# Full attention as one program with its norm, and rows of maxima carried by transfers

### What does this kernel compute?

```python
def _L0_attn_b_ref(X, Wq, Wk, Wv, Wpost):   # 16 heads of 64, in 4 groups
    Q = (X @ Wq).reshape(n, s, NUM_GROUPS, HEADS_PER_GROUP, KEY_WIDTH)
    K = (X @ Wk).reshape(n, s, NUM_GROUPS, KEY_WIDTH)
    V = (X @ Wv).reshape(n, s, NUM_GROUPS, VALUE_WIDTH)
    scale = 1.0 / math.sqrt(KEY_WIDTH)
    raw = jnp.einsum('bsgwe,btge->bstgw', Q, K * scale)
    attn = jax.nn.softmax(raw, axis=2)
    A = jnp.einsum('bstgw,btge->bsgwe', attn, V).reshape(n, s, NUM_HEADS * VALUE_WIDTH)
    P = A @ Wpost
    return X + P
...
x = x + _L0_attn_b_ref(_layernorm(x, axis=-1), L0_attn_b_Wq, L0_attn_b_Wk, L0_attn_b_Wv, L0_attn_b_Wpost)
```

### What does the change do?

Norm, residual and heads become one program. The transposes of `y`, the first group's keys and the first looks are woven together by chunks of 512 tokens. The first block's looks go over keys in the outer loop and queries in the inner one, and the first 24 looks alternate between `psM` and the upper half of `psS`. The negated maxima are turned by VectorE in blocks of 32 by 32, written to DRAM by four transfers, and read back by one transfer that gives each partition the whole row; the transposes on TensorE and the copies on ScalarE are gone. The residual is added on GpSimd alone.

```diff
-        with ExitStack() as ctx_y:
-            y = Space(nc, ctx_y, "by").sb("y", [P, NT, D])
-            norm_phase(nc, "bn", g.x, y, g, (yT, None, None, 0), loads=loads, loaded=loaded)
-            add_phase(nc, "bx", g.x, y)
-        b_heads_phase(nc, g, HeadSems(sem_maker(nc, "bk")), yT, wk, wv, wq, wp)
-
-
-def b_heads_phase(nc, g, k, yT, wk, wv, wq, wp):
+        b_heads_phase(nc, g, HeadSems(sem_maker(nc, "bk")), yT, wk, wv, wq, wp, loads, loaded)
+
+
+def b_heads_phase(nc, g, k, yT, wk, wv, wq, wp, loads, loaded):
...
-        nm = m.sb("nm", [P, 2, 4, 2])
+        nm = m.sb("nm", [P, 2, 32])
+        nmT = m.sb("nmT", [P, 2, 32])
...
+        kept = nc.dram_tensor("b_kept_rows", [2, 8, 4, 32], F32, kind="Internal").ap()
...
+        def row_wait(eng, j):
+
+            eng.wait_ge(k.row_in[j % 2], 16 * (j // 2 + 1))
+
+        def chunk_and_queries(n):
+
+            j, i = divmod(n, KEYS)
+            a, b = divmod(i, 4)
+            return (a, b) if j == 0 else (b, a)
+
+        def looked_at(n):
+
+            return psS[:, 2:4] if n < LEAD and n % 2 else psM[:]
+
+        @block.sync
+        def _(sp):
+            for place, source in loads:
+                sp.dma_start(place, source).then_inc(loaded, 16)
+            sp.wait_ge(loaded, 16 * len(loads))
+            for j in range(BLOCKS):
+                sp.wait_ge(k.turned, j + 1)
+                if j > 1:
+                    row_wait(sp, j - 2)
+                for b in range(4):
+                    sp.dma_start(kept[j % 2, :, b, :], nmT[32 * b:32 * b + 8, j % 2, :]).then_inc(k.row_out, 16)
+                sp.wait_ge(k.row_out, 64 * (j + 1))
+                if j > 1:
+                    wait(sp, k.filled_act, fills_by(KEYS * (j - 1) - 2))
+                    wait(sp, k.filled_dve, fills_by(KEYS * (j - 1) - 1))
+                sp.dma_start(row[:, j % 2], kept[j % 2].rearrange("(h q) b i -> h (q b i)", h=2).partition_broadcast(P))\
+                  .then_inc(k.row_in[j % 2], 16)
...
+            for c in range(NC):
+                cut = slice(4 * c, 4 * c + 4)
+                pool.wait_ge(n_.normed, c + 1 + base)
+                pool.tensor_tensor(g.x[:, cut, :], g.x[:, cut, :], y[:, cut, :], ALU.add).then_inc(k.y_joined, 1)
...
+            def turn_y(c):
+
+                pe.wait_ge(n_.normed, c + 1 + base)
+                wait(pe, n_.evacuated, c - 1, base_T)
+                for j in range(4):
+                    last = pe.transpose(psS[:, c % 2, j * P:(j + 1) * P], y[:, 4 * c + j, :], g.ident[:])
+                last.then_inc(n_.transposed, 1)
+
+            def first_keys(c):
+
+                pe.wait_ge(n_.evacuated, c + 1 + base_T)
+                wait(pe, k.kr_kept, c)
+                keys_of(0, c, psO[:])
+
             def values(t):
 
                 i = t // 2
-                pe.wait_ge(k.kr_kept, i % 4 + 1)
                 if t % 2 == 0:
-                    wait(pe, k.v_kept, i - 3)
-                pe.matmul(psS[:, i % 4, (t % 2) * 2 * P:(t % 2 + 1) * 2 * P], yT[:, t * P:(t + 1) * P], wv[:],
+                    wait(pe, k.v_kept, i - 1)
+                pe.matmul(psS[:, i % 2, (t % 2) * 2 * P:(t % 2 + 1) * 2 * P], yT[:, t * P:(t + 1) * P], wv[:],
                           start=t % 2 == 0, stop=True, skip_group_check=True).then_inc(k.v_done, 1)
 
             def queries(j):
 
-                wait(pe, k.qr_kept, min(j, 1))
-                wait(pe, k.row_kept, 2 * (j - 1))
+                wait(pe, k.qr_kept, j)
+                wait(pe, k.added, j - 3)
                 if chunk_of(j - 3):
                     gr, c = chunk_of(j - 3)
                     pe.wait_ge(k.kr_kept, 4 * gr + c + 1)
...
             def look(n):
 
-                j, i = divmod(n, KEYS)
-                q, c = divmod(i, 4)
+                j = n // KEYS
+                c, q = chunk_and_queries(n)
                 pe.wait_ge(k.qr_kept, j + 1)
                 pe.wait_ge(k.kr_kept, 4 * (group(j) + 1) if group(j) else c + 1)
-                wait(pe, k.topped, n)
+                wait(pe, k.topped, n if n > LEAD else n - 1)
                 for h in range(2):
-                    last = pe.matmul(psM[:, h, :], qr[half[h], j % 3, q * P:(q + 1) * P],
+                    last = pe.matmul(looked_at(n)[:, h, :], qr[half[h], j % 3, q * P:(q + 1) * P],
                                      kr[half[h], group(j) % 2, c * BANK:(c + 1) * BANK], start=True, stop=True)
                 last.then_inc(k.looked, 1)
...
-            def spread(j, h):
-
-                if h == 0:
-                    pe.wait_ge(k.negated, j + 1)
-                    pe.wait_ge(k.qr_kept, min(j + 2, BLOCKS))
-                    wait(pe, k.added, j - 1)
-                else:
-                    pe.wait_ge(k.row_kept, 2 * j + 1)
-                for i in range(4):
-                    last = pe.transpose(psW[:, i * P:(i + 1) * P], nm[:, j % 2, i, h:h + 1].broadcast_to([P, P]), g.ident[:])
-                last.then_inc(k.turned, 1)
-
-            for c in range(NC):
-                keys_of(0, c, psS[:, c, :])
+            turn_y(0)
+            pe.wait_ge(loaded, 16 * len(loads))
+            first_keys(0)
             queries(0)
-            pe.wait_ge(k.zeroed, 1)
+            turn_y(1)
+            first_keys(1)
+            pe.wait_ge(k.zeroed, 2)
...
+                if d in (-12, -11):
+                    turn_y(d + 14)
...
+                if -10 <= d < -2:
+                    values(2 * d + 20)
...
-                if dl in (5, 6) and exists(j + 1):
-                    spread(j + 1, dl - 5)
                 if dl == 7 and chunk_of(j):
                     gr, c = chunk_of(j)
-                    pe.wait_ge(k.row_kept, 2 * j + 4)
+                    pe.wait_ge(k.added, j)
                     keys_of(gr, c, psW[:])
...
             def top(n):
 
-                j, i = divmod(n, KEYS)
-                q, c = divmod(i, 4)
+                j = n // KEYS
+                c, q = chunk_and_queries(n)
                 dve.wait_ge(k.looked, n + 1)
-                if i == 0:
+                if n % KEYS == 0:
                     wait(dve, k.negated, j - 1)
-                dve.tensor_reduce(mx[:, j % 2, q, :, c], psM[:], axis=AX.X, op=ALU.max).then_inc(k.topped, 1)
+                dve.tensor_reduce(mx[:, j % 2, q, :, c], looked_at(n), axis=AX.X, op=ALU.max).then_inc(k.topped, 1)
 
             def negate(j):
 
                 dve.wait_ge(k.topped, (j + 1) * KEYS)
-                wait(dve, k.turned, 2 * (j - 1))
-                dve.tensor_reduce(nm[:, j % 2], mx[:, j % 2], axis=AX.X, op=ALU.max, negate=True)\
-                   .then_inc(k.negated, 1)
+                wait(dve, k.turned, j - 1)
+                dve.tensor_reduce(nm[:, j % 2, 0:8].rearrange("p (h q) -> p q h", h=2), mx[:, j % 2], axis=AX.X,
+                                  op=ALU.max, negate=True).then_inc(k.negated, 1)
+
+            def turn(j):
+                if j == 0:
+                    dve.wait_ge(k.zeroed, 2)
+                dve.wait_ge(k.negated, j + 1)
+                wait(dve, k.row_out, 64 * (j - 1))
+                dve.transpose(nmT[:, j % 2, :], nm[:, j % 2, :]).then_inc(k.turned, 1)
...
+                dve.wait_ge(k.y_joined, c + 1)
...
-            def keep_row(j, h):
-                act.wait_ge(k.turned, 2 * j + h + 1)
-                wait(act, k.filled_act, fills_by(KEYS * (j - 1) - 2) if j > 1 else 0)
-                wait(act, k.filled_dve, fills_by(KEYS * (j - 1) - 1) if j > 1 else 0)
-                act.copy(row[:, j % 2, h, :], psW[:]).then_inc(k.row_kept, 1)
-
             def fill(n):
 
                 j = n // KEYS
-                act.wait_ge(k.row_kept, 2 * j + 2)
-                if n < 2:
+                row_wait(act, j)
+                if n == 0:
                     act.wait_ge(k.v_kept, NT // 2)
+                if n == 1:
+                    act.wait_ge(k.topped, LEAD)
                 wait(act, k.exped, n - 1)
                 act.copy(psS[:, 2 * (n % 2):2 * (n % 2) + 2, :], row[:, j % 2]).then_inc(k.filled_act, 1)
...
+            square(0)
+            square(1)
+            square(2)
+            keep_yT(0)
+            square(3)
+            keys_of(0, 0, psO[:])
             queries(0)
+            for c in range(1, NC):
+                keep_yT(c)
+                keys_of(0, c, psO[:])
```

More of the change, by code:

```diff
@@ L1520, in __init__ @@
     def __init__(self, sem):
+        self.y_joined = sem("y_joined")
         self.zeroed = sem("zeroed")
@@ L1533, in __init__ @@
         self.turned = sem("turned")
-        self.row_kept = sem("row_kept")
+        self.row_out = sem("row_out")
+        self.row_in = [sem("row_in0"), sem("row_in1")]
         self.scored = sem("scored")
@@ L1595, in attention_b @@
         loaded = m.sem("loaded")
-        with ExitStack() as ctx_y:
-            y = Space(nc, ctx_y, "by").sb("y", [P, NT, D])
-            norm_phase(nc, "bn", g.x, y, g, (yT, None, None, 0), loads=loads, loaded=loaded)
-            add_phase(nc, "bx", g.x, y)
```

(100 more changed lines are left out.)

### Where does the old version spend its time?

How to read it: one execution, slowest core, us unless ns; L and a number is a source line. 1 busy time by engine, 2 the same in 40 slices (tenths; PEclk the granted TensorE clock), 3 DMA queues, 4 the chain that set the end, 5 groups by cost and what they waited for, 6 DMA issues and landing times. The chain is left out here.

```text
span 2494.2 us, 45962 instructions
## 1 busy us (share of the span) xinstructions
PE 2207.2 (88%) x16472; PEld 1167.6 (47%) x16472; DVE 1898.8 (76%) x2676; ACT 1727.3 (69%) x3665; POOL 1597.8 (64%) x990
## 2 busy tenths in 40 slices
PE   3687579988967999999999999999999958898797
PEld 1463248746843333333333333333333314686487
DVE  6777877796766777787877877778788649778776
ACT  2682588698734777777777777777777748877885
POOL 3000572293213998999989999899999978425722
PEclk9888789999977999999999999999999979999999
DMA  2100102002000000000000000000000000110020
GB/s 72 44 4 1 29 22 64 15 2 53 19 24 1 1 1 1 1 1 1 1 1 1 1 1 1 1 1 1 1 1 1 1 19 11 44 42 15 21 50 18
DMA packets 35526, 36.38 MB, mean 15 GB/s; under 512 B 12948, under 2 KB 24360, under 8 KB 35304
## 3 DMA queue, kind: packets, MB, share of 16 engines
q1 hardware_dynamic: 35304, 33.45, 5.5%
HBM read 12.99 MB, written 1.05 MB: 6 GB/s over the span
## 5 line engine op out<-in xcount | busy, mean ns | idle before, releaser
L1659 POOL TENSOR_TENSOR bh_acc<-bh_acc,bh_pt 128x1024 f32<-128x1024 f32 x448 | 1059.2, 2364 | 106.7 <-ACT bh_pt L1894 50.5
L1796 DVE TENSOR_REDUCE bh_mx<-bh_psM 128x2 f32<-128x1024 f32 x512 | 622.2, 1215 | 249.6 <-PE bh_psM L1692 249.6
L1894 ACT ACTIVATE bh_pt<-bh_psS 128x1024 f32<-128x1024 f32 x512 | 496.9, 1022 | 275.7 <-PE bh_psS L1707 274.8
L1719 PE MATMUL bh_psO<-bh_pt,bh_v 128*64 128x512 f32 x2048 | 495.7, 605 | 0.0
L1707 PE MATMUL bh_psS<-bh_qT,bh_kT 64*128 64x512 f32 x2048 | 484.2, 591 | 1.4 <-ACT bh_psS L1882 1.4
L1882 ACT COPY bh_psS<-bh_row 128x1024 f32<-128x1024 f32 x321 | 324.9, 1030 | 0.0
L1692 PE MATMUL bh_psM<-bh_kr,bh_qr 64*128 64x512 f32 x1024 | 268.1, 518 | 20.9 <-DVE bh_mx L1796 16.5
L1707 PEld LDWEIGHTS bh_psS<-bh_qT,bh_kT 64*128 64x128 f32 x2048 | 193.8, 186 | 142.3 <-issue 94.7
L1829 DVE COPY bh_psS<-bh_row 128x1024 f32<-128x1024 f32 x191 | 232.7, 1219 | 30.1 <-ACT bh_pt L1894 30.0
L1692 PEld LDWEIGHTS bh_psM<-bh_kr,bh_qr 64*128 64x128 f32 x1024 | 105.0, 186 | 307.0 <-issue 302.4
L1719 PEld LDWEIGHTS bh_psO<-bh_pt,bh_v 128*64 128x64 f32 x2048 | 124.3, 136 | 221.4 <-issue 203.0
(11 more groups left out here) (309 smaller groups left out, 4073.4 us busy)
## 6 DMA issues: line engine op xcount, KB each, us to landing
f0l_rot<-f_V SPq DMA_DIRECT2D x64, 128.0 KB, 2.4
f1l_rot<-f_V SPq DMA_DIRECT2D x64, 128.0 KB, 2.4
f_wqkv<-in_wqkv SPq DMA_DIRECT2D x4, 768.0 KB, 4.3
g_tab<-in_tables SPq DMA_DIRECT2D x1, 2048.0 KB, 9.3
f_w<-in_w SPq DMA_DIRECT2D x4, 341.0 KB
a_v<-a_v SPq DMA_DIRECT2D x8, 144.0 KB, 2.7
f_fwo<-in_fwo SPq DMA_DIRECT2D x4, 256.0 KB
out_x<-g_x SPq DMA_DIRECT2D x1, 1024.0 KB, 5.1
```

The source lines that it names most:

```text
L1659: pool.tensor_tensor(acc[:, j % 2], acc[:, j % 2], pt[:, n % RING], ALU.add).then_inc(k.summed, 1)
L1719: last = pe.matmul(psO[half[h], :], v[:, kt, gr * B_HD:(gr + 1) * B_HD], pt[:, n % RING, h, :], start=kt == 0, stop=kt == KEYS - 1)
L1796: dve.tensor_reduce(mx[:, j % 2, q, :, c], psM[:], axis=AX.X, op=ALU.max).then_inc(k.topped, 1)
L1894: act.activation(pt[:, n % RING], psS[:, 2 * (n % 2):2 * (n % 2) + 2, :], ACT.Exp).then_inc(k.exped, 1)
```

### What were the times without the change?

| what | value |
|---|---|
| time, median of 3 runs | 2492.56 us (2492.36 to 2495.14) |
| profiled execution | 2495.97 us, span 2494.2 us |
| TensorE busy | 2207.2 us, 88% of the span |
| VectorE busy | 1898.8 us, 76% |
| ScalarE busy | 1727.3 us, 69% |
| GpSimd busy | 1597.8 us, 64% |
| sum of probabilities (line 1659) | x448, 2364 ns each, GpSimd |
| row maximum (line 1796) | x512, 1215 ns each, VectorE |
| exponential (line 1894) | x512, 1022 ns each, ScalarE |
| transfers on the page | 128 KB in 2.4 us, 2048 KB in 9.3 us, median from issue to landing |

### Faster or slower?

New time over old: 0.9736, so faster.

The changed kernel takes 2427.1 us (median of 4 runs, 2424.45 to 2430.86) against 2493.85 us for the kernel before: a ratio of 0.9736 with a 95% interval of 0.9721 to 0.9751, or about 66.8 us less. The profiled execution took 2430.86 us with a span of 2429.1 us.

What follows compares the result with a forecast made beforehand. The prediction took TensorE, busy 399.1 us of a 400 us stretch, to set the pace once the heads run. Gains of 36 + 11 + 10 = 57 us from 2493.85 us gave 2435 us, range 2420 to 2456.

Steps and rivals of the forecast that it cites:

- 36 us from TensorE's transposes: Steady stream of blocks: taking two groups of four transposes off TensorE saves 1.16 us a block, 36 us over 31 blocks.
- 11 us from an earlier first look: Start of the heads: with one program the first look begins near 721 instead of 732.53, 11 us earlier.
- 10 us from shorter first looks: Looks before the first score: two pairs of banks bring 52.5 us to about 42 us, 10 us less.
- new block of 37.9 us: Steady blocks: after losing the transposes a block takes about 37.9 us, still above GpSimd's 35.4 us.
- GpSimd's 35.4 us: Steady blocks: the time GpSimd alone would need for a block, about 35.4 us, against the block's 39.0 us before.
- estimated at 7 to 9 us: Row of maxima through DRAM: two transfers in sequence take 7 to 9 us, hidden within some 18.8 us.
- The failed step: Looks before the first score: two pairs approach TensorE's 36 us busy, plus turns and woven keys, about 42 us.
- the first two terms: Steady blocks without TensorE's transposes, 36 us, and the first look beginning earlier with one program, 11 us.
- the third: Looks before the first score: two pairs of banks shorten this stretch by 10 us.

### Why was the prediction right in the steady part and on the transfers, and too small at the start?

The time before was 2493.85 us and the time after is 2427.1 us; the forecast was 2435 us, made of 36 us from TensorE's transposes, 11 us from an earlier first look and 10 us from shorter first looks (the stretch from the first look to the first score). The traces give 33.7, 9.9 and 23.2 us, which but for rounding are the 66.7 us by which stage b, from the first copy into yT to the last addition to x, got shorter.

- **The steady part: TensorE was the limit, and the transposes were its cost.** This is half of the gain and was shown both ways. With the eight transposes a block put back on TensorE, nobody reading their result, stage b took 33.9 us longer and the kernel 2456.44 us; with two ScalarE copies a block put back instead, stage b took the same time and the kernel 2424.89 us. Each group of four held TensorE for 0.58 us, two groups to a block, and the additions to x that close the blocks moved together from 38.6 to 37.5 us, or from 39.7 to 38.5: over the first 28 of these distances from 39.07 to 37.91 us on average, by the 1.16 us of the two holds. (The forecast's new block of 37.9 us is 37.8 by its own terms, 39.0 less 1.16.)
- **A small part of the 36 us was lost at the end.** The forecast let all 31 blocks gain. The last two do not: they took 34.8 and 29.2 us before and take 34.9 and 30.2 us now. The looks run ahead and have ended there, and GpSimd is busy 33.04 of 34.9 us in the last block but one, as it was 32.94 of 34.8 before; in the last block TensorE waits 7.3 us for GpSimd's sums, in both kernels. A microsecond less of TensorE buys nothing there. That GpSimd sets the pace at the end is read from the traces; no run changed its work. The forecast compared GpSimd's 35.4 us with the average block and not with the lighter last ones.
- **The transfers stayed hidden, as forecast.** The way of a row of maxima through DRAM was estimated at 7 to 9 us. It took 5.8 us, and the row was wanted some 17 us after it was sent.
- **The earlier first look: 11 us forecast, 9.9 measured, but not from merging alone.** With norm and residual run as separate programs again, stage b took 6.2 us longer and the kernel 2431.98 us, and the first look began 14.1 us after the first copy into yT, 6.9 us more than in the changed kernel. The other 3.0 us go with starting the looks after the first chunk of keys, a part that no run undid alone.
- **The shorter first looks were mis-sized: 10 us forecast, 23.2 measured.** Before, one pair of banks passed to and fro: TensorE filled it with a look's products, VectorE took their maxima, and each waited for the other. The failed step took TensorE's 36.0 us busy in that stretch of 52.5 us as the floor that two pairs would approach, and added the transposes and keys woven in, 42 us in all. But those 36.0 us were counted at a granted clock of 0.62, that is, mostly at the lower of the two levels, 1.2 and 2.4 GHz. With two pairs the stretch took 29.4 us: the clock was 1.00 and TensorE had 25.85 us of work there, with 98 matrix operations recorded where there were 92; VectorE, busy 27.36 of the 29.4 us, set the pace. With one pair of banks put back and the rest of the new start kept, the stretch was 52.4 us again, the clock 0.65, and the kernel 2448.46 us. So the second pair is the whole of this gain. It acts twice: it ends the taking of turns, in which a look cost 1.91 us while the clock was high, and it keeps TensorE fed, whereas with one pair a look grew to 2.20 us once the clock had fallen. 24 looks of 1.91 us would be 45.8 us, so by estimate some 16 of the 23 us are the turns and some 7 the clock; no run separated the two.

The time came out 8 us below the forecast. It lay within the stated range because that range reached 15 us below 2435 us, and because the first two terms, some 3 us too large together, took back part of the 13 us that the third lacked; nothing in the forecast's working stood for those 13 us, so that much of the closeness is luck.

The Trainium skill's page "TensorE: Matmul & The Clock Gate" (section "A second HAM failure mode: psum-queue depth-cycling") tells of a kernel whose short TensorE pauses between groups, as it cycled through PSUM banks, made the clock swing between its two levels. This case's traces agree: with one pair, where TensorE paused at each look, the clock swung (in the kernel before it was 0.95 from 755.3 to 766.8 us and 0.50 from there to 785.0) and came to 0.62 and 0.65 over the looks; with two it was 1.00 and 0.95.

The main causes of the result are therefore the work taken off TensorE in the steady part, where it set the pace, 33.9 us by the transposes, and the waiting between TensorE and VectorE that the second pair of banks ended, 23.0 us; merging gave 6.2 us. These add to 63.1 of the 66.7 us; the order of the looks, not run alone, is the likeliest place of the rest.

### What carries over to other kernels?

Where an engine is busy 399 of 400 us, a small helper operation on it can cost its full hold, as the 1.16 us a block did here: look for another engine or a transfer that can carry it with time to spare, and check the lighter stretches at the ends, where the next engine takes over. Where two engines take turns on one buffer, a second buffer can bring the time down to near the busy time of the slower one, here to 29.4 us with VectorE busy 27.36. Before a TensorE busy time is used as such a floor, read the granted clock beside it, as TensorE's part of the first looks needed 36 us at 0.62 and, with slightly more operations in it, less than 26 us at 1.00.

### What did the runs show of the hardware?

- A row of 1024 values, written to DRAM by four transfers of 1 KB and read back to all 128 partitions (512 KB), took 5.8 us from the first issue to landing: 2.2 us to the issue of the read, in one block, and for the read a median of 3.6 us, within 3.3 to 3.8 over 32 times.
- A transpose of 128 by 128 shows a median of 273 ns in the records of the kernel with the transposes put back, but four in a row held TensorE for 0.58 us, 0.145 us each. The Trainium skill's page "TensorE: Matmul & The Clock Gate" (section "Part 4: PE-mode transpose") names about 275 ns for one in a kernel, for another type of data; the record here agrees, and the hold in a row is about half of it.
- VectorE took maxima out of one pair of banks while TensorE filled the other with no visible cost: 1.22 us each, against 1.23 us with one pair.
